# Weighting the attention values in two turns per head group instead of three

## The chip, the cores and the metric

The kernel runs on one core of a Trainium2 chip, as one launch for all 8 batches. The metric is the device time of that launch in microseconds (us). All engines below are of that one core: PE is TensorE, DVE is VectorE, ACT is ScalarE, POOL is GpSimd, SP is SyncE, which only issues DMAs.

## The reference, cut to what matters

The input x is 8 batches of 512 tokens by 128 channels, float32. For each batch:

```
q, k, v = up(x @ W_down)                      # 16 heads of 8; half of q and k rotated
scores  = (q @ k^T) / sqrt(8), causal         # 512 x 512 per head
att     = softmax(scores)
y       = att @ v                             # the product the change reorders
x1      = layernorm(x + y @ Wc)
out     = layernorm(x1 + fp6(x1) @ fp6(W)^T + b)
```

`fp6` divides each run of 32 values by its largest magnitude over 7.5 and rounds to a grid of six-bit floats.

## The kernel before, in words

The tokens of a batch are four blocks of 128 rows, the 16 heads four groups of four. The loop (`all_steps`) runs over batches b, groups g of a batch (group number n = 4b + g), and slots s = 0 to 10. Each engine has its own copy of this loop with its part of the work written into it by hand (slot numbers); engines meet only in semaphores. Every engine takes its instructions in order.

In the slots of group n three stages of three groups run beside each other:

- **Query scores of group n + 2** (`query_scores`, L536 to L565). PE writes scores with queries as rows into the two double banks `sq_ps`, six tiles, two slots to a tile (L558 the product, L562 the causal mask). DVE takes the row maximum of each tile (L875, `query_max`), and PE's tile t + 2 waits for DVE's tile t (L547). POOL splits the maxima into three bf16 parts (L1150 to L1158), PE transposes them in slot 3 ("mT", L508), ACT copies that out (L718), and SP sends it by DMA into rows of `q_stack` (L408), so that the key scores of the next group come out with the maximum subtracted.
- **Key scores of group n** (`key_scores`, L567 to L585). PE writes scores with keys as rows into two banks `sk_ps`, ten tiles, one in each of slots 0 to 9; ACT takes the exponential of each into `probs` (L773). Key tile u waits until exponential u - 2 is done (L572). POOL clears the upper triangle of diagonal blocks: in slots 4 and 8 of the same group for key blocks 0 and 1 (L1167), in slot 1 of the next group for blocks 3 and 2 (L1176, L1180).
- **Values of group n - 1** (`weigh_values`, L591 to L612, called in L628). PE multiplies the cleared probabilities, 128 keys by a range of queries, with the values of one head (`v_aug`, 32 columns) into a strip of 32 partitions of `o_ps`. It runs in three turns: slot 0 key block 0 (queries 0 to 512), slot 3 key block 1 (queries 128 to 512), slot 6 key blocks 3 and 2 (128 and 256 queries); each turn is four heads, so four float32 matmuls for a key block, which the trace records as eight. A turn waits for POOL's clears (L599): two of the group's four ahead of slots 0 and 3, all four ahead of slot 6. After slot 6 of every second group ACT copies `o_ps` out (L767), and PE transposes that in slot 10 (L512).

PE's order within a slot: odd slots and slot 10 begin with the query scores, then the key tile, the turn of values if the slot has one, and one use of the shared bank `misc`; even slots have the key tile, the turn, the `misc` use, and then the query scores (L620 to L633). The uses of `misc` around the change (`misc_uses`, L61): in slot 1 "xqT" in group 0 (L528, copied out by ACT L763), "yT" in group 1 (L517, ACT L760), "projR" in group 2 (L500, ACT L705); in slot 3 "mT" in every group; in slot 5 "ffn" in group 0 (L532, read by DVE L905) and "attn" in group 1 (L523, read by DVE L926). Each waits until the use before it has been taken out of the bank (L496).

ACT has more than the exponentials in slots 0 to 3: in group 1, from batch 2 on, one piece of the output normalisation per slot (L726); in group 2, from batch 1 on, one piece of x1 per slot (L737), and up to batch 5 also "projR" in slot 2. In each slot the exponential is last. From the four pieces of x1 DVE computes the quantisation: amax in slot 4 of group 2 (L935), then scales, division (L944), exponent (L948), two rounding constants (L952, L954), mixed with its row maxima; in group 3 POOL adds and subtracts one constant (L1229, L1233), DVE the other (L959, L963), and DVE takes the smaller in slot 7 (L968).

Of the kernel before, what the change touches and what calls it, by code (L numbers as in the profile page):

```python
# [126 lines left out]
def reached(eng, sem, count):  # L127

    if not isinstance(count, int) or count > 0:
        eng.wait_ge(sem, count)  # L130
# [14 lines left out]
def build(nc, x, xT_dram, downT, up, wc, ffn_w, ffn_b, rotary, out):  # L145
    with ExitStack() as ctx:
# [297 lines left out]
        def _(pe):  # L444

            pe.wait_ge(zeros_set, 2)
            for _ in range(WARM):
                pe.matmul(o_ps[:], ident_bf[:], ident_bf[:].unsqueeze(1).to_broadcast([P, T // P, P]),
                          start=True, stop=True)
# [3 lines left out]
            for i, loaded in enumerate((w_loaded["q"], w_loaded["k"])):  # L453
                pe.wait_ge(loaded, 16)
                up_i = up_sb[:, i * w:(i + 1) * w].rearrange("p (k d h) -> p k d h", k=3, h=2)
                for pair in range(H // 2):
                    mm = pe.matmul(cer[:, :, i, :, 2 * pair:2 * pair + 2],
                                   w_downT[:, i, pair * P:(pair + 1) * P], up_i,
                                   start=True, stop=True, skip_group_check=True)
            mm.then_inc(w_fused, 1)  # L460
            pe.wait_ge(w_fused_sb, 1)
            for i in range(2):
# [5 lines left out]
                if i == 0:  # L468
                    pe.wait_ge(w_loaded["v"], 16)
                    for pair in range(H // 2):  # L470
                        mm = pe.matmul(o_ps[:, 2 * DH * pair:2 * DH * (pair + 1)],
                                       w_downT[:, 2, pair * P:(pair + 1) * P], up_sb[:, 2 * w:],
                                       start=True, stop=True, skip_group_check=True)
# [3 lines left out]
            for t in range(TB):  # L477
                mm = pe.matmul(o_ps[:, t * C:(t + 1) * C], xT[0][:, t * P:(t + 1) * P], w_v[:],
                               start=True, stop=True)
# [105 lines left out]
                mm.then_inc(sk_ready, 1)  # L585


            turns = {0: [(0, 0, 512)], 3: [(1, 128, 512)], 6: [(3, 384, 512), (2, 256, 512)]}
            cleared = {0: 2, 3: 2, 6: 4}

            def weigh_values(n, g, s, b, par):  # L591


                if s == 0:
                    if g % 2 == 0:
                        reached(pe, o_taken, 2 * b + g // 2)
                    if g == 0:
                        pe.wait_ge(bank_taken["v"], b + 1)
                pe.wait_ge(diag_cleared, 4 * n + cleared[s])  # L599
                pr = probs[g % 2]  # L600
                for kb, q0, q1 in turns[s]:
                    for j in range(HG):
                        if kb == 2:
                            p_t = pr[:, HG, 2 * P * j:2 * P * (j + 1)]
                        else:
                            col = (0, T - P, None, T)[kb]
                            p_t = pr[:, j, col + q0:col + q1]
                        mm = pe.matmul(o_ps[VW * j:VW * (j + 1), q0:q1], v_aug[par][:, kb, HG * g + j, :],  # L608
                                       p_t, start=(s == 0 and g % 2 == 0), stop=(s == 6 and g % 2 == 1),
                                       skip_group_check=True)  # L610
                if s == 6:
                    mm.then_inc(o_ready, 1)  # L612

            def first_half(s):
# [2 lines left out]
            def step(b, par):  # L617
                for g in range(GROUPS):
                    n = GROUPS * b + g
                    for s in range(SLOTS):  # L620

                        q_args = (n + 2, g, s, b + (g >= 2), par if g < 2 else 1 - par)
                        if is_group(n + 2) and not first_half(s):
                            query_scores(*q_args)
                        if is_group(n) and s < KTILES:
                            key_scores(n, g, s, par)
                        if is_group(n - 1) and s in turns:
                            weigh_values(n - 1, (g - 1) % GROUPS, s, b if g else b - 1, par if g else 1 - par)  # L628
                        for i, (ug, us, what) in enumerate(misc_uses()):
                            if (ug, us) == (g, s) and use_happens(what, b, g):  # L630
                                use_misc(i, b, par)
                        if is_group(n + 2) and first_half(s):
                            query_scores(*q_args)  # L633
# [698 lines left out]
```

## Time and profile before

| | |
|---|---|
| three runs | 420.32 us median (417.88 to 421.53) |
| the profiled execution | 421.97 us, of which its span 420.4 us |
| PE busy | 365.5 us (87%) |
| DVE busy | 318.1 us (76%) |
| ACT busy | 250.1 us (59%) |
| POOL busy | 232.2 us (55%) |

The span runs from the first to the last instruction; 1.57 us of the profiled execution lie around it. All rows of the trace are of this one execution. The ends of PE's matmuls are modelled, so PE's starts say more than its durations. The chain of waits is followed back from the last instruction of the span to what released each piece; in it, a piece lasts until the next one begins.

### The profile page before, as it was taken

Reading aid. Unit: us, or ns where it says so; the run is one execution under the profiler, and the core shown is the slowest. Engines: PE = TensorE matmul, PEld = TensorE weight load, DVE = VectorE, ACT = ScalarE, POOL = GpSimd, SP = SyncE. Lnnn points to the kernel's source line nnn. Section 1 sums busy time; section 2 is a strip of 40 time slices with the busy share of each in tenths; the row PEclk is TensorE's granted clock in tenths of the full one; section 3 lists DMA queues with packets and bytes.
Section 4 is the critical chain, followed back from the end, with each engine's and each line's share of the span. In section 5 each row is a group of like instructions: output and inputs, shape, how many; then the busy total and the mean of one; then the engine's idle time right before and its main releaser. Section 6 shows DMA issues by size and latency. Waiting matters only on the chain.

```text
span 420.4 us, 8130 instructions
## 1 busy us (share of the span) xinstructions
PE 365.5 (87%) x2859; PEld 188.8 (45%) x2859; DVE 318.1 (76%) x531; ACT 250.1 (59%) x497; POOL 232.2 (55%) x411
## 2 busy tenths in 40 slices
PE   7916997999989999899989998999899999987603
PEld 5413443445544554455445543554445445532302
DVE  3555774667798888978897889788988797856484
ACT  1220174776776678567857786677667666768300
POOL 9700133534377648664876477745785448446561
PEclk9755598999999999999999999999999999999965
DMA  8178347414741375236523654166405700001000
GB/s 242 44 176 187 99 95 182 106 52 94 182 105 53 78 177 131 60 88 151 123 61 88 159 113 101 53 161 142 103 27 141 164 28 26 4 4 51 2 25 25
DMA packets 31704, 40.99 MB, mean 98 GB/s; under 512 B 4128, under 2 KB 28064, under 8 KB 29504
## 3 DMA queue, kind: packets, MB, share of 16 engines
q1 hardware_dynamic: 30832, 39.69, 39.2%
q10 hardware_dynamic: 832, 0.79, 0.8%
q8 instruction: 23, 0.38, 0.4%
q14 instruction: 17, 0.14, 0.1%
HBM read 25.40 MB, written 14.68 MB: 95 GB/s over the span
## 4 chain that ended last, share of the span: by engine, by line
PE 53%; DVE 18%; POOL 10%; issue 6%; DMA 6%; ACT 5%; ACTq 1%; POOLq 0%; SPq 0%; DVEq 0%
PE o_ps L608 12%; PE sq_ps L558 11%; PE sk_ps L583 10%; DVE neg_max L875 9%; PE sq_ps L562 4%; PE misc L500 4%; DMA q_stack<-maxT 3%; POOL r_odd L1233 2%; POOL r_odd L1229 2%; ACT probs L773 2%; PE misc L532 2%; ACT x L737 2%; DVE t_q L968 1%; PE misc L523 1%; DMA k_rows<-e_parts 1%
## 5 line engine op out<-in xcount | busy, mean ns | idle before, releaser
L875 DVE TENSOR_REDUCE neg_max<-sq_ps 128x2 f32<-128x1024 f32 (+2 forms) x192 | 195.2, 1038 | 57.9 <-PE sq_ps L562 56.6
L773 ACT ACTIVATE probs<-sk_ps 128x512 f32<-128x512 f32 x320 | 183.3, 595 | 70.2 <-PE sk_ps L583 66.4
L558 PE MATMUL sq_ps<-k_stack,q_stack 72*128 72x512 bf16 (+3 forms) x512 | 119.4, 314 | 10.8 <-DVE neg_max L875 7.0
L583 PE MATMUL sk_ps<-q_stack,k_stack 128*128 128x512 bf16 (+3 forms) x512 | 116.5, 302 | 8.0 <-ACT probs L773 4.6
L1167 POOL TENSOR_SCALAR_AFFINE_SELECT probs<-probs 128x512 f32<-128x512 f32 x64 | 42.1, 658 | 94.8 <-ACT probs L773 94.8
L608 PE MATMUL o_ps<-probs,v_aug 128*32 128x512 f32 (+3 forms) x1024 | 89.7, 445 | 3.4 <-POOL probs L1180 3.0
L562 PE MATMUL sq_ps<-neg_mask,ident_bf 128*128 128x128 bf16 (+2 forms) x352 | 89.0, 253 | 0.0
L558 PEld LDWEIGHTS sq_ps<-k_stack,q_stack 72*128 72x128 bf16 x512 | 47.0, 100 | 75.8 <-issue 30.5
L583 PEld LDWEIGHTS sk_ps<-q_stack,k_stack 128*128 128x128 bf16 x512 | 42.5, 98 | 50.0 <-ACT probs L773 19.0
L1117 POOL TENSOR_SCALAR max_parts<-neg_max 128x16 bf16<-128x16 f32 x32 | 6.6, 207 | 59.5 <-DVE neg_max L875 59.5
L562 PEld LDWEIGHTS sq_ps<-neg_mask,ident_bf 128*128 128x128 bf16 x352 | 35.7, 101 | 5.6 <-issue 0.3
L608 PEld LDWEIGHTS o_ps<-probs,v_aug 128*32 128x32 f32 x1024 | 22.1, 108 | 29.3 <-issue 18.6
L1176 POOL TENSOR_SCALAR_AFFINE_SELECT probs<-probs 128x512 f32<-128x512 f32 x32 | 23.6, 738 | 0.0
L718 ACT ACTIVATE maxT<-misc 48x128 bf16<-48x128 bf16 x32 | 8.6, 268 | 22.2 <-PE misc L508 22.2
L1180 POOL TENSOR_SCALAR_AFFINE_SELECT probs<-probs 128x512 f32<-128x512 f32 x32 | 20.8, 651 | 0.0
L500 PE MATMUL misc<-xT,w_cer 128*128 128x512 f32 x36 | 19.5, 622 | 0.0
L726 ACT ACTIVATE out_sb<-r,shift,rstd 128x128 f32<-128x128 f32 x28 | 13.4, 487 | 9.5 <-POOL shift L1134 9.5
L737 ACT ACTIVATE x<-r,shift,rstd 128x128 f32<-128x128 f32 x28 | 13.6, 486 | 4.6 <-POOL shift L1134 4.6
L1124 POOL TENSOR_TENSOR rstd<-var_eps,neg_half 128x4 f32<-128x4 f32 x14 | 14.3, 1018 | 1.2
L798 DVE BATCH_NORM_STATS2 stats<-r 128x6 f32<-128x128 f32 x56 | 12.2, 280 | 0.5
L767 ACT ACTIVATE o_sb<-o_ps 128x512 f32<-128x512 f32 x16 | 9.6, 598 | 4.4 <-PE o_ps L608 3.7
L508 PEld LDWEIGHTS misc<-ident_bf,max_parts 128*48 128x48 bf16 x32 | 3.2, 99 | 19.8 <-issue 19.8
(153 smaller groups left out, 425.8 us busy)
## 6 DMA issues: line engine op xcount, KB each, us to landing
k_stack<-k_rows SPq DMA_DIRECT2D x15, 576.0 KB
q_stack<-q_rows SPq DMA_DIRECT2D x45, 192.0 KB
k_rows<-c_parts SPq DMA_DIRECT2D x24, 192.0 KB, 3.3
k_rows<-e_parts SPq DMA_DIRECT2D x21, 192.0 KB, 3.2
xT<-in_xT_dram SPq DMA_DIRECT2D x8, 256.0 KB, 2.9
x_res<-in_x_dram SPq DMA_DIRECT2D x8, 256.0 KB, 3.0
out_dram<-out_sb SPq DMA_DIRECT2D x7, 256.0 KB, 3.7
probs<-in_downT_dram SPq DMA_DIRECT2D x3, 512.0 KB, 5.3
```

The costliest lines, as they stand in the source:

```text
L500: mm = pe.matmul(misc[:], w_cer[:, kind, :], xT[par][:], start=True, stop=True)
L558: pe.matmul(bank[:, i * width:(i + 1) * width], q[0:STACK, h, qb * P:(qb + 1) * P], k[0:STACK, h, 0:width], start=(i == 0), stop=False, sk ...
L562: mm = pe.matmul(diag, ident_bf[:], neg_mask[:, 0:nh, :], start=False, stop=True, skip_group_check=True)
L583: mm = pe.matmul(ps_t[:, col:col + T - kb * P], k[:, h, kb * P:(kb + 1) * P], q[:, h, kb * P:T], start=True, stop=True, skip_group_check=True)
L608: mm = pe.matmul(o_ps[VW * j:VW * (j + 1), q0:q1], v_aug[par][:, kb, HG * g + j, :], p_t, start=(s == 0 and g % 2 == 0), stop=(s == 6 and ...
L737: ins = nc.scalar.activation(x1[:, t, :], r1[:, t, :], ACT.Identity, bias=shift[0][:, t:t + 1], scale=rstd[0][:, t:t + 1])
L773: nc.scalar.activation(probs[g % 2][:, s // 2, half:half + T], sk_ps[s % 2][:], ACT.Exp, scale=SCALE).then_inc(exp_ready, 1)
L875: nc.vector.tensor_reduce(dst, src, AX.X, ALU.max, negate=True).then_inc(sq_taken, 1)
L1124: nc.gpsimd.tensor_tensor(rstd[i][:], var_eps[i][:], neg_half[:], ALU.pow) \
L1167: nc.gpsimd.affine_select(out=d, in_=d, compare_op=ALU.is_ge, fill=0.0, base=0, pattern=[[0, 2], [0, 2], [1, P]], channel_multiplier=-1) \
L1176: nc.gpsimd.affine_select(out=d, in_=d, compare_op=ALU.is_ge, fill=0.0, base=0, pattern=[[0, HG], [1, P]], channel_multiplier=-1) \
L1180: nc.gpsimd.affine_select(out=d, in_=d, compare_op=ALU.is_ge, fill=0.0, base=0, pattern=[[0, HG], [1, P]], channel_multiplier=-1) \
```

## The change

The turn of slot 3 goes away. Its four matmuls (key block 1, queries 128 to 512) are issued in slot 0, behind the four of key block 0. The turn of slot 6 stays. The flags that open and close the accumulation are now read off the key block, and the waits and signals off the first and last turn.

```diff
-            turns = {0: [(0, 0, 512)], 3: [(1, 128, 512)], 6: [(3, 384, 512), (2, 256, 512)]}
-            cleared = {0: 2, 3: 2, 6: 4}
+            turns = {0: [(0, 0, 512), (1, 128, 512)], 6: [(3, 384, 512), (2, 256, 512)]}
+            cleared = {0: 2, 6: 4}
...
-                if s == 0:
+                if s == min(turns):
...
-                                       p_t, start=(s == 0 and g % 2 == 0), stop=(s == 6 and g % 2 == 1),
+                                       p_t, start=(kb == 0 and g % 2 == 0), stop=(kb == 2 and g % 2 == 1),
...
-                if s == 6:
+                if s == max(turns):
                     mm.then_inc(o_ready, 1)
```

## Rows read from the trace of the kernel before

**Rows 1.** The page's chain that ended last, share by engine

```profile
PE 53%; DVE 18%; POOL 10%; issue 6%; DMA 6%; ACT 5%; ACTq 1%; POOLq 0%; SPq 0%; DVEq 0%
```

**Rows 2.** The chain in order of time, batch 4 and tail: start, us, what

```profile
222.79 0.99 PE o_ps L608 x8
...
225.10 0.22 PE sk_ps L583
...
225.98 0.78 PE o_ps L608 x8
...
226.93 0.32 PE sk_ps L583
...
229.30 0.79 PE o_ps L608 x16
...
246.47 0.93 PE misc L500 x2
...
247.43 0.60 ACT r_sb L705
...
249.30 0.70 DVE amax L935
...
256.01 1.55 DVE neg_max L875 x2
...
258.99 1.23 POOL r_odd L1229
...
263.63 1.03 DVE t_q L968
...
266.69 0.99 PE o_ps L608 x8
...
392.17 1.12 PE misc L532 x8
```

**Rows 3.** Timeline of PE: start, us, instruction, idle before and releaser

```profile
224.28 0.38 PE L583 MATMUL sk_ps<-q_stack,k_stack 128*128 128x384 bf16 x2
...
226.86 0.39 PE L583 MATMUL sk_ps<-q_stack,k_stack 128*128 128x512 bf16 x1
...
235.37 0.38 PE L583 MATMUL sk_ps<-q_stack,k_stack 128*128 128x384 bf16 x2
...
237.95 0.39 PE L583 MATMUL sk_ps<-q_stack,k_stack 128*128 128x512 bf16 x1
...
257.02 0.39 PE L558 MATMUL sq_ps<-k_stack,q_stack 72*128 72x512 bf16 x1 [0.68 <-DVE neg_max L875]
...
333.42 0.38 PE L583 MATMUL sk_ps<-q_stack,k_stack 128*128 128x384 bf16 x2
333.99 0.39 PE L583 MATMUL sk_ps<-q_stack,k_stack 128*128 128x512 bf16 x1 [0.19 <-ACT probs L773]
```

**Rows 4.** Timeline of ACT, same columns

```profile
224.69 0.60 ACT L773 ACTIVATE probs<-sk_ps 128x512 f32<-128x512 f32 x1 [1.25 <-PE sk_ps L583]
225.19 0.59 ACT L763 ACTIVATE xqT<-misc 128x512 f32<-128x512 f32 x1
225.67 1.09 ACT L773 ACTIVATE probs<-sk_ps 128x512 f32<-128x512 f32 x2
...
235.78 0.60 ACT L773 ACTIVATE probs<-sk_ps 128x512 f32<-128x512 f32 x1
...
236.66 0.58 ACT L760 ACTIVATE yT<-misc 128x512 f32<-128x512 f32 x1
237.14 0.59 ACT L773 ACTIVATE probs<-sk_ps 128x512 f32<-128x512 f32 x1
...
333.36 0.58 ACT L773 ACTIVATE probs<-sk_ps 128x512 f32<-128x512 f32 x1
...
334.22 0.58 ACT L773 ACTIVATE probs<-sk_ps 128x512 f32<-128x512 f32 x1
...
391.43 0.60 ACT L763 ACTIVATE xqT<-misc 128x512 f32<-128x512 f32 x1 [1.55 <-PE misc L528]
```

## The prediction

> **What bounds the kernel now.** I read three views in this order: the chain that ended last (first by engine, then in order of time), the timeline of PE around the turns, and the timeline of ACT beside it. By engine the chain is more than half PE, then DVE and POOL [rows 1]. That average hides the point, so the chain in order of time comes next. From batch 1 on it has one pattern per batch; batch 4 stands for it, from 222.79 to 266.69, so 43.90 us, and batches 2 to 5 repeat it [rows 2]. Its groups 0 and 1 are nothing but PE, every matmul in program order, all three turns among them. In group 2 PE holds the chain only up to "projR" in slot 1 (246.47). Then it goes to ACT (projR's copy at 247.43, then the last pieces of x1), from there to DVE (amax at 249.30), and it stays on DVE to the end of the group (256.01) without a gap. In group 3 it is on POOL (258.99), then DVE (263.63), then back on PE at the next batch's slot 0 [rows 2]. So a group pays for PE's time in groups 0 and 1, in group 2 only for what lies ahead of projR, and in group 3 not at all.
>
> The second thing to see is where ACT stands. In slots 1 to 4 of group 0, exponential 1 starts 0.41 after key tile 1 does (224.28 to 224.69, with ACT idle before it), and ACT then runs without a gap: the xqT copy at 225.19, exponential 2 at 225.67 [rows 3, 4]. Group 1 has the same 0.41 (235.37 to 235.78), and between exponentials 1 and 2 two pieces more [rows 3, 4]. PE's key tile 4 waits for exponential 2. Where it waits for ACT, a key tile starts 0.05 after the exponential's end (333.36 + 0.58 = 333.94, tile at 333.99) [rows 3, 4].
>
> **What the change removes, part by part.** The turn of slot 3 costs 0.78 in the chain, and the first wide key tile behind it takes 0.32, where the same tile takes 0.22 with none just ahead (225.98, 226.93 and 225.10 in [rows 2]). So 0.78 + 0.10 = 0.88 leaves slot 3, with one wait (for the two clears that slot 0 has already waited for: nothing).
>
> **What it adds.** Slot 0 gets the same 384 columns for four heads, behind the 512 it has. The price follows from two rows. The slot-0 turn with 512 columns costs 0.99, the slot-3 turn with 384 costs 0.78 [rows 2]: 0.21 per 128 columns, 0.63 to 0.64 for 384. And slot 6, which already puts two key blocks (128 + 256 columns) into one turn, costs 0.79, no more than 384 columns in one piece [rows 2], so a second block in a turn pays only its columns. The bounds are 0.63 and the full 0.88; I take 0.64. No wait is added: block 1 needs the clears that slot 0 waits for anyway.
>
> On PE alone each group gains 0.88 - 0.64 = 0.24. With 32 groups that would be 7.7 us.
>
> **What it moves.** The 0.64 now stands ahead of everything PE does in slots 0 to 3: query tiles 0 and 1, key tiles 1 to 3, and the misc use of slot 1. All of that is 0.64 late, and is only paid back after slot 3, if PE can then run ahead. No DMA and no other engine's instruction changes place.
>
> *Group 0, batches 2 to 7.* Key tile 1 sets exponential 1 and with it ACT's gapless run, so exponential 2 is 0.64 late. It ended at 225.67 + 0.60 = 226.27, plus 0.05 for the signal 226.32; key tile 4 started at 226.86 [rows 3, 4]. The slack is 0.54, and PE, which would come 0.24 early, has to wait: 0.64 - 0.54 = **+0.10** instead of -0.24. Behind tile 4 the group runs on as before. Batch 1's group 1, with only the yT copy on ACT, is built like it: seven in all, **+0.7**. Bounds: -0.24 (if ACT catches up) to +0.64 each.
>
> *Group 1, batches 2 to 7.* The same, but ACT has two output pieces more in the run. Exponential 2 ends at 237.14 + 0.59 = 237.73, with the signal 237.78; key tile 4 starts at 237.95 [rows 3, 4]. The slack is 0.17, so **+0.47**, six times **+2.8**. Bounds as above.
>
> *Group 2, batches 1 to 5.* projR is 0.64 later, so is ACT's copy, which is the chain, and so are the last pieces of x1, amax and the whole run of DVE [rows 2]. What is saved in slot 3 comes behind projR, where PE is not the bound. **+0.64**, five times **+3.2**. Bounds: 0.4 (if the order of ACT gives some back) to 0.64.
>
> *Group 2, batch 6.* There is no projR; only exponential 1 stands in front of the last pieces. It starts at 334.22, and by the 0.41 above key tile 1 (333.42) would allow 333.83 [rows 3, 4]. Slack 0.39, **+0.25**; bounds 0 to 0.64.
>
> *Group 3, batches 1 to 6.* The longer turn of slot 0 is followed by a query tile that sits 0.68 waiting for DVE [rows 3], and DVE is late by as much as everything else. The 0.64 fits into that wait: **0**. That cover is thin (0.04); without it each group would cost up to 0.64, though even then the chain here is POOL's and DVE's [rows 2]. The gain of slot 3 is worth nothing here, for the same reason.
>
> *The tail.* The last group's values run after all scores. There the slot-3 turn hides ACT's xqT copy (391.43 + 0.60 = 392.03) from the product that needs it, at 392.17 [rows 2, 4]. After the change transposes and copy are 0.64 later with nothing to hide the copy: 392.03 + 0.64 + 0.05 = 392.72, **+0.55**. Bounds -0.24 to 0.64.
>
> *The six others* (batch 0's three, batch 1's group 0, batch 7's groups 2 and 3) I take at 0: they have the same late exponentials against the same shorter slot 3. Bounds -0.24 to +0.64 each, -1.5 to +3.8 together.
>
> **Sum.** 0.7 + 2.8 + 3.2 + 0.25 + 0.55 = +7.5 us, on the profiled 421.97: 429.5. The median of the runs shown, 420.32, lies 1.65 lower, so I forecast 420.32 + 7.5 = 427.8, slower by 1.8%.
>
> **The rivals.** *PE is the bound everywhere (faster).* Every group keeps its 0.24: 7.7 us less, 412.6. For it speaks PE's share of the chain [rows 1]; against it that in groups 2 and 3 the chain is not on PE [rows 2], and that key tile 4 stands just behind ACT [rows 3, 4]. It decides if ACT catches up 0.64 in slots 1 to 4. The saving in it is that of a mode change: the turns use tiles of 128x32, all around them 128x128. The Trainium skill (TensorEngine Tiling (Array Packing), Tiling Modes) says that changing the tiling mode, not just the tile, drains TensorE; one pair of changes less per group then favours the change. The trace agrees: 0.32 against 0.22 behind a turn [rows 2].
>
> *ACT catches up in groups 0 and 1, but projR stays late (no change).* 13 groups of -0.24 are -3.1, group 2 +3.2 and +0.25, the tail +0.55: +0.9, so 421.2. For it: ACT is busy for little more than half of the span; against it: in exactly these slots it has no gap [rows 4].
>
> *The moved columns cost more than columns (slower still).* If block 1 in slot 0 pays 0.88 instead of 0.64, every late start grows by 0.24: 19 places add 4.6, so 432.4. The slot-6 turn speaks against it [rows 2].
>
> **How the numbers follow.** A measurement of this kernel tells about 1% (4.2 us) from no change. My forecast has 0.70, PE-bound everywhere 0.06, no change 0.17, slower still 0.07. Of my forecast's own spread (424 to 431) a small part, 0.04, lies within 1%. So faster 0.06, same 0.21, slower 0.73. The range leaves out the faster rival and the far end of the slower one: 421 to 432.
>
> **What would show it.** In the changed profile the slot-0 turn should stand as 16 records over about 1.63 us, and no turn between key tile 3 and mT. In groups 0 and 1 key tile 4 should be named as waiting for ACT, and the chain should pass through exponentials there. amax in group 2 should stand 0.6 further behind slot 0. The period of batches 2 to 5 should grow from 43.9 to about 45.1. I am wrong if PE stays without a wait from slot 0 to slot 10 in groups 0 and 1 (first rival), if the period stays at 43.9 (second), or if the merged turn takes nearer 1.9 (third).

## The result, and the profile after

| | median of the runs | lowest to highest |
|---|---|---|
| before | 420.88 us (4 runs) | 417.88 to 421.53 |
| after | 429.31 us (4 runs) | 427.05 to 431.2 |

The ratio after to before is 1.0194, with a 95% interval of 1.0153 to 1.0236. The kernel became 1.9% slower; 427.8 us was forecast. The profiled execution of after took 427.05 us, its span 425.5 us, against 421.97 and 420.4 before. All ratios here compare executions in the chip's normal state, and of all that are reported only two of e6's ten (427.62 and 429.56 us) were in a slower one.

The timeline of PE in the kernel after, around the turns of groups 0 to 3 of batch 4 and in the tail (start, us, instruction, idle time before it and what ended it):

```profile
222.43 1.71 PE L608 MATMUL o_ps<-probs,v_aug 128*32 128x512 f32 x16
...
226.68 0.39 PE L583 MATMUL sk_ps<-q_stack,k_stack 128*128 128x512 bf16 x1 [0.17 <-ACT probs L773]
...
233.62 1.71 PE L608 MATMUL o_ps<-probs,v_aug 128*32 128x512 f32 x16
...
237.85 0.22 PE L508 MATMUL misc<-ident_bf,max_parts 128*48 128x128 bf16 x1 [0.32 <-ACT yT L760]
238.25 0.39 PE L583 MATMUL sk_ps<-q_stack,k_stack 128*128 128x512 bf16 x1 [0.18 <-ACT probs L773]
...
244.83 1.71 PE L608 MATMUL o_ps<-probs,v_aug 128*32 128x512 f32 x16
...
249.89 0.39 PE L583 MATMUL sk_ps<-q_stack,k_stack 128*128 128x512 bf16 x1 [0.51 <-ACT probs L773]
...
251.39 0.39 PE L583 MATMUL sk_ps<-q_stack,k_stack 128*128 128x512 bf16 x1 [0.23 <-ACT probs L773]
...
256.21 1.71 PE L608 MATMUL o_ps<-probs,v_aug 128*32 128x512 f32 x16
257.96 0.39 PE L558 MATMUL sq_ps<-k_stack,q_stack 72*128 72x512 bf16 x1
...
262.83 0.86 PE L608 MATMUL o_ps<-probs,v_aug 128*32 128x128 f32 x16 [1.09 <-POOL probs L1180]
...
396.36 1.13 PE L532 MATMUL misc<-ffn_wT,xqT 128*128 128x128 f32 x8 [0.78 <-ACT xqT L763]
```

And the slot-6 turn of group 3 in the kernel before:

```profile
261.91 0.86 PE L608 MATMUL o_ps<-probs,v_aug 128*32 128x128 f32 x16 [0.50 <-POOL probs L1180]
```

The slot-0 turn now has 16 records. In groups 0 and 1 three waits are new, each with a name. Key tile 4 of group 0 (226.68) and of group 1 (238.25) waits for an exponential, where it had no wait before (226.86 and 237.95 in [rows 3]), and mT in group 1 waits for ACT's copy of yT. In group 2 two key tiles wait for exponentials (249.89, 251.39). In group 3 the 0.68 that the query tile waited for DVE [rows 3] is gone: the longer turn fills it (257.96, no wait). What slot 3 gives back there is spent on another wait: the slot-6 turn waits 1.09 for POOL's clears where it waited 0.50, and starts as far behind the slot-0 turn as before (262.83 - 256.21 = 6.62 against 261.91 - 255.27 = 6.64). In the tail the ffn product waits 0.78 for the xqT copy that the slot-3 turn used to hide.

The timeline of ACT in the kernel after, same columns, groups 0, 1 and 2 of the same batch:

```profile
225.05 0.60 ACT L773 ACTIVATE probs<-sk_ps 128x512 f32<-128x512 f32 x1 [1.90 <-PE sk_ps L583]
225.55 0.59 ACT L763 ACTIVATE xqT<-misc 128x512 f32<-128x512 f32 x1
226.02 1.09 ACT L773 ACTIVATE probs<-sk_ps 128x512 f32<-128x512 f32 x2
...
236.24 0.60 ACT L773 ACTIVATE probs<-sk_ps 128x512 f32<-128x512 f32 x1 [0.78 <-PE sk_ps L583]
...
237.60 0.59 ACT L773 ACTIVATE probs<-sk_ps 128x512 f32<-128x512 f32 x1
...
248.37 0.60 ACT L705 ACTIVATE r_sb<-misc 128x512 f32<-128x512 f32 x1 [0.32 <-PE misc L500]
```

The wait for exponential 1 in group 0 grew from 1.25 [rows 4] to 1.90, by 0.65: ACT starts its run late by the columns that were added to slot 0, and from there it has no gap to make them up. It is in the same order as before, just later.

The page's chain that ended last in the kernel after, share by engine:

```profile
PE 56%; ACT 12%; DVE 11%; POOL 10%; issue 5%; DMA 4%; ACTq 1%; POOLq 0%; SPq 0%; DVEq 0%
```

And the same chain in order of time, batch 4 (start, us, what):

```profile
225.05 0.60 ACT probs L773
...
237.60 0.60 ACT probs L773
...
244.90 1.64 PE o_ps L608 x16
...
247.42 0.93 PE misc L500 x2
...
248.37 0.60 ACT r_sb L705
...
251.47 1.28 POOL e_sin L1213
...
252.83 1.80 POOL e_rot L1219
...
255.18 0.59 ACT probs L773
...
256.28 1.64 PE o_ps L608 x16
...
260.24 0.32 PE sk_ps L583
```

Against [rows 1] ACT's share went from 5% to 12% and DVE's from 18% to 11%. That is no sign of a slower ACT. In groups 0 and 1 the chain now passes through exponentials and a copy (225.05, 237.60), as the prediction said it would; that is 3.07 of the 4.79 us that ACT has more in the chain of batch 4. And in group 2 it leaves ACT by POOL's e_sin and e_rot instead of DVE's amax, which is where DVE's share went. Both paths come behind projR's copy on ACT and both moved by the same 0.64: DVE's amax starts 250.24 - 244.83 = 5.41 behind the turn, against 249.30 - 244.53 = 4.77 before, and ACT's copy of e_rot's result 254.65 - 244.83 = 9.82 against 253.71 - 244.53 = 9.18. Two paths that end almost together can change places in the chain without either being worth more; shares of the chain are to be read with that in mind.

**The period as the measure.** All kernels here were compared by the times from one slot-0 turn to the next on PE (starts in the timeline), since in batches 2 to 5 those repeat to 0.02 us in all but a few places (group 1 in batch 5 of after, 11.28, and in batch 2 of e1, 12.07; groups 2 and 3 of e4), whereas whole executions of one kernel scatter by up to 5.6 us (the kernel before, run beside e1 to e4: 419.71 to 425.29). Batch 4, in us:

| kernel | group 0 | group 1 | group 2 | group 3 | period |
|---|---|---|---|---|---|
| before | 11.09 | 10.72 | 10.74 | 11.35 | 43.90 |
| after | 11.19 | 11.21 | 11.38 | 11.33 | 45.11 |
| after less before | +0.10 | +0.49 | +0.64 | -0.02 | +1.21 |
| forecast | +0.10 | +0.47 | +0.64 | 0 | +1.21 |

### The profile page after: what moved, and what is told of

Same layout as the page of the kernel before. It is cut to its first block, busy times and chain, and to the rows that moved or that the text cites. A ratio compares the mean times of both kernels' runs of the same rounds, so it can differ in the third digit from the quotient of the medians.

```text
span 425.5 us, 8130 instructions
## 1 busy us (share of the span) xinstructions
PE 363.0 (85%) x2859; PEld 191.3 (45%) x2859; DVE 317.8 (75%) x531; ACT 246.2 (58%) x497; POOL 231.8 (54%) x411
## 4 chain that ended last, share of the span: by engine, by line
PE 56%; ACT 12%; DVE 11%; POOL 10%; issue 5%; DMA 4%; ACTq 1%; POOLq 0%; SPq 0%; DVEq 0%
PE o_ps L608 15%; PE sq_ps L558 12%; PE sk_ps L583 11%; ACT probs L773 6%; DVE neg_max L875 5%; PE sq_ps L562 5%; PE misc L500 4%; POOL r_odd L1233 2%; POOL e_rot L1219 2%; PE misc L532 2%; PE misc L523 2%; POOL e_sin L1213 2%; DMA q_stack<-maxT 2%; DVE t_q L968 1%; DMA k_rows<-e_parts 1%
## 5 line engine op out<-in xcount | busy, mean ns | idle before, releaser
L608 PE MATMUL o_ps<-probs,v_aug 128*32 128x512 f32 (+3 forms) x1024 | 82.2, 439 | 6.4 <-POOL probs L1180 6.0
L583 PEld LDWEIGHTS sk_ps<-q_stack,k_stack 128*128 128x128 bf16 x512 | 41.6, 98 | 57.9 <-ACT probs L773 28.6
L608 PEld LDWEIGHTS o_ps<-probs,v_aug 128*32 128x32 f32 x1024 | 25.4, 109 | 44.7 <-issue 33.0
L726 ACT ACTIVATE out_sb<-r,shift,rstd 128x128 f32<-128x128 f32 x28 | 13.4, 488 | 9.5 <-POOL shift L1134 9.5
L671 ACT ACTIVATE v_aug<-misc 128x256 f32<-128x256 f32 x14 | 4.6, 381 | 13.7 <-PE misc L503 13.7
```

The costliest lines, as they stand in the source:

```text
L583: mm = pe.matmul(ps_t[:, col:col + T - kb * P], k[:, h, kb * P:(kb + 1) * P], q[:, h, kb * P:T], start=True, stop=True, skip_group_check=True)
```

## The experiments

All seven compute the whole reference. Each diff is against the kernel after. Their ratios stand against the kernel before on the same chip (median 421.75 us for e1 to e4, 421.28 us for e5 to e7).

**e1: the merged turn in group 2 of each batch only; three turns elsewhere.**

```diff
-            turns = {0: [(0, 0, 512), (1, 128, 512)], 6: [(3, 384, 512), (2, 256, 512)]}
+            two = {0: [(0, 0, 512), (1, 128, 512)], 6: [(3, 384, 512), (2, 256, 512)]}
+            three = {0: [(0, 0, 512)], 3: [(1, 128, 512)], 6: [(3, 384, 512), (2, 256, 512)]}
+            by_group = [two if g in (2,) else three for g in range(GROUPS)]
...
-                        if is_group(n - 1) and s in turns:
+                        if is_group(n - 1) and s in by_group[g]:
```

> Two turns only where the loop is in group 2 of a batch, three turns elsewhere. Late-start theory (the merged turn makes everything behind it in slots 0 to 3 late by 0.64, and a group pays what its ACT run and projR cannot absorb): the period of batches 2 to 5 goes from 43.90 to 44.54, all of it in group 2; the whole time +3.4 us (424.3). Even-price theory (each merged turn costs the same wherever it stands, a quarter of the 1.21 per batch): 44.20, +2.1 us.

**e2: the same with `g in (0, 1)`: merged in groups 0 and 1 and in the tail.**

```diff
-            by_group = [two if g in (2,) else three for g in range(GROUPS)]
+            by_group = [two if g in (0, 1) else three for g in range(GROUPS)]
```

> Two turns only where the loop is in groups 0 and 1 of a batch (and in the tail), three turns in groups 2 and 3. Late-start theory: period 44.47, of which 0.10 in group 0 and 0.47 in group 1; the whole time +4.0 us with the tail's 0.55 (424.9). Even-price theory: 44.50, but 0.30 in each of the two groups.

Measured, batch 4: e1 11.09, 10.72, 11.39, 11.33, period 44.53; e2 11.19, 11.21, 10.74, 11.35, period 44.49. Times: e1 426.02 us, ratio 1.0089 (1.0049 to 1.013); e2 426.26 us, ratio 1.0109 (1.0039 to 1.0179). Each group pays for its own turn and for nothing else, and the two parts, +0.63 and +0.59, add up to 1.22, where the whole is +1.21. That refutes the theory of an even price per turn, which had 44.20 for e1 and 0.30 in each group of e2. So the loss has two places of about equal weight. e2 also refutes the rival in which ACT catches up and only projR is late: that one had groups 0 and 1 gaining. In e1's profile group 1 of batch 2 took 12.07, with three turns in it: key tile 0 of the next group waited 1.49 there for a DMA into `q_stack`. That wait is no part of the +0.63, which batches 3 to 5 show alike.

**e3 and e7: ACT's pieces of the output in group 1 (L726) are taken out of slots 0 to 3.** The forecast put two more pieces of ACT's between exponentials 1 and 2 than in group 0, and so explained +0.47 there against +0.10. There is one more: of the two pieces in that place in group 1, yT's copy has its like in group 0's copy of xqT, and the other is the output piece of slot 2.

```diff
-                        if g == 1 and s < TB and is_batch(b - 2):
+                        if g == 1 and 5 <= s < 5 + TB and is_batch(b - 2):
-                            t = s
+                            t = s - 5
```

That is e3; e7 has 4 in place of 5.

> The changed kernel with ACT's four output pieces of group 1 (L726) in slots 5 to 8 instead of 0 to 3, so that the ACT run between exponentials 1 and 2 is one piece (0.38) shorter. Late-start theory: key tile 4 of group 1 comes 0.37 earlier after slot 0, the period goes from 45.11 to 44.74, the whole time 2.2 us below the changed kernel. Even-price theory, or one in which the wait is for the empty slot 3 as such: 45.11, no difference.

> The changed kernel with ACT's four output pieces of group 1 in slots 4 to 7: as in the run with slots 5 to 8, key tile 4 of group 1 comes 4.25 behind the slot-0 turn instead of 4.63, but no piece stands in slot 8 beside the copy of projC, so the next group's key tile 0 should not wait for exponential 8. Late-start theory: group 1 10.84 instead of 11.21, period 44.74. If the gain is lost again: 45.1.

The timeline of PE in e3:

```profile
239.90 0.39 PE L583 MATMUL sk_ps<-q_stack,k_stack 128*128 128x512 bf16 x1 [0.18 <-ACT probs L773]
...
246.56 0.38 PE L583 MATMUL sk_ps<-q_stack,k_stack 128*128 128x512 bf16 x1 [0.54 <-ACT probs L773]
```

And in e7:

```profile
235.23 1.71 PE L608 MATMUL o_ps<-probs,v_aug 128*32 128x512 f32 x16
...
239.48 0.39 PE L583 MATMUL sk_ps<-q_stack,k_stack 128*128 128x512 bf16 x1 [0.18 <-ACT probs L773]
...
245.76 0.38 PE L583 MATMUL sk_ps<-q_stack,k_stack 128*128 128x512 bf16 x1 [0.16 <-ACT probs L773]
```

e7 hit: group 1 is 10.83, the period 44.74, the time 427.07 us, ratio 1.0122 (1.0083 to 1.016). Key tile 4 comes 239.48 - 235.23 = 4.25 behind the turn, against 238.25 - 233.62 = 4.63 after, so that one piece costs 0.38 there, and without it group 1 pays +0.11 instead of +0.49. The same move with three turns was not run; there key tile 4 waits for nothing (237.95 in [rows 3]). e3 missed: key tile 4 gained the same 0.38, yet group 1 stayed at 11.22 and the period at 45.12 (428.63 us, ratio 1.0165, 1.0109 to 1.0222). In slot 8 a moved piece comes behind another copy of ACT's (projC's, L709), exponential 8 is late, and the next group's key tile 0 (246.56) waits 0.54 for it. A gain in the middle of a group had turned into a wait at its end. One slot earlier (e7) the same tile waits 0.16.

**e4: the merged turn in slot 3 instead of slot 0.** Then nothing in slots 0 to 3 is late.

```diff
-            turns = {0: [(0, 0, 512), (1, 128, 512)], 6: [(3, 384, 512), (2, 256, 512)]}
-            cleared = {0: 2, 6: 4}
+            turns = {3: [(0, 0, 512), (1, 128, 512)], 6: [(3, 384, 512), (2, 256, 512)]}
+            cleared = {3: 2, 6: 4}
```

> Two turns as in the change, but key blocks 0 and 1 both in slot 3, none in slot 0. Late-start theory: nothing in slots 0 to 3 is late; groups 0 and 1 keep the whole 0.24 of a saved turn, group 2 gets projR's copy 0.33 earlier (then ACT's own order binds), group 3 nothing: period 43.09, the tail 0.85 shorter, the whole time 6.5 us below the kernel before (414.4). Theory that two turns cost more than three by themselves: period 45.1, 429.

The timeline of PE in e4:

```profile
216.02 0.40 PE L558 MATMUL sq_ps<-k_stack,q_stack 72*128 72x128 bf16 x4 [0.66 <-DVE neg_max L875]
...
218.85 0.39 PE L558 MATMUL sq_ps<-k_stack,q_stack 72*128 72x512 bf16 x1 [1.56 <-DVE neg_max L875]
...
266.24 3.15 PE L608 MATMUL o_ps<-probs,v_aug 128*32 128x512 f32 x16
```

It missed widely, on the far side: 438.59 us, ratio 1.0388 (1.0318 to 1.0458), period 46.87 in batch 4 and 45.24 in batches 3 and 5. The expectation had asked what waits behind the turn and not what waits beside it. In slot 1 PE's query tile waits until DVE is through with the group's row maxima; the turn in slot 0 stood in that time. Without it PE waits 1.56 in group 3 (218.85), where it waited 0.68 [rows 3], and in groups 0 and 1 DVE waits 2.05 for the tile behind the one long turn, where it waited 1.19 before. The ordinary period, 45.24, lies near the 45.1 of the rival by which two turns cost more than three by themselves; the named waits speak against that reading, and so does e6 below, where three turns lose too. Part of batch 4's loss is the clock: the turn at 266.24 took 3.15 instead of 1.71, and those 1.44 are what its group 3 has over the same group of batch 3 (11.62 against 10.18, counted here from the turn in slot 3). The windows of e4 (from : to, length, then busy time and count of PE, its weight loads, DVE, ACT, POOL, then PE's granted clock, DMA share, GB/s):

```profile
262.00:266.00 4.00, 2.40 (x17) 1.08 (x15) 3.93 (x9) 1.53 (x3) 0.87 (x5) 0.97 0.54 126
266.00:270.00 4.00, 4.00 (x23) 1.07 (x22) 3.47 (x4) 1.11 (x4) 4.00 (x5) 0.60 0.00 0
```

PE had stood still for much of the first stretch, and the next was granted 0.60, so most of it ran at the lower of the two levels (1.2 of 2.4 GHz). The wait alone doesn't decide it: behind the same 1.56 in batch 3 (218.85) the turn took its 1.71.

**e5: block 1 goes to slot 6 instead, so slot 3 is emptied and slot 0 stays short.** It takes the late start away and leaves the missing cover.

```diff
-            turns = {0: [(0, 0, 512), (1, 128, 512)], 6: [(3, 384, 512), (2, 256, 512)]}
+            turns = {0: [(0, 0, 512)], 6: [(1, 128, 512), (3, 384, 512), (2, 256, 512)]}
```

> Two turns, key block 1 joined to blocks 3 and 2 in slot 6; slot 0 as before the change, so nothing in slots 0 to 3 starts late. If a group pays because slot 3 no longer gives ACT time (key tile 4 must wait for exponential 2 whichever way the turn went), the cost in groups 0 and 1 is the same as in the change: 0.88 leaves slot 3, 0.34 and 0.71 of it come back as waiting, 0.64 is added in slot 6: +0.10 and +0.47; in groups 2 and 3 the query tiles behind the longer slot 6 come late for DVE, some 0.35 each: period 45.2. If only the late start in slots 0 to 3 costs, groups 0 to 2 keep the 0.24 of a saved turn or stay as they were: 43.4 to 43.9.

The timeline of PE in e5:

```profile
226.38 0.39 PE L583 MATMUL sk_ps<-q_stack,k_stack 128*128 128x512 bf16 x1 [0.18 <-ACT probs L773]
...
237.93 0.39 PE L583 MATMUL sk_ps<-q_stack,k_stack 128*128 128x512 bf16 x1 [0.18 <-ACT probs L773]
...
262.94 1.50 PE L608 MATMUL o_ps<-probs,v_aug 128*32 128x384 f32 x24 [1.10 <-POOL probs L1180]
```

Measured 11.16, 11.22, 10.90, 12.10, period 45.38, against 45.2 expected: 431.64 us, ratio 1.0222 (1.0165 to 1.028). The rival (43.4 to 43.9) is refuted. In groups 0 and 1 the loss is the same as in the kernel after (+0.07 and +0.50 against +0.10 and +0.49), though nothing stands ahead of exponential 1 that was not there before: PE reaches key tile 4 early, waits for ACT there, and pays the columns in slot 6. So it makes no difference in these groups whether the columns go ahead or behind; key tile 4 is tied to ACT, and only what PE does while ACT works is free. The other two groups were mis-sized against each other, +0.16 and +0.75 where +0.35 each was expected. projR is not late here. In group 3 PE waits 1.10 at slot 6 for POOL's clears, so that turn starts when POOL allows it, 262.94 - 256.06 = 6.88 behind the slot-0 turn against 6.64 before; and its 384 added columns, standing behind that wait, have nothing to fill: from its start to the next slot-0 turn it is 5.22 against 4.71.

**e6: three turns again, but block 1 in slot 2 instead of slot 3.**

```diff
-            turns = {0: [(0, 0, 512), (1, 128, 512)], 6: [(3, 384, 512), (2, 256, 512)]}
-            cleared = {0: 2, 6: 4}
+            turns = {0: [(0, 0, 512)], 2: [(1, 128, 512)], 6: [(3, 384, 512), (2, 256, 512)]}
+            cleared = {0: 2, 2: 2, 6: 4}
```

> Three turns, with key block 1 in slot 2 behind key tile 2 instead of slot 3. Exponentials 1 and 2 and projR are then on time, and PE has the same cover between key tiles 2 and 4: groups 0 and 1 unchanged (11.09 and 10.72). In group 2 query tile 1 comes 0.88 late to DVE, whose row maximum of it stands ahead of amax: +0.66. Period 44.56. If lateness hurt only through the exponentials and projR, 43.90.

The chain in order of time in the kernel before and then in e6, slots 2 and 3 of group 0:

```profile
225.32 0.17 PE sq_ps L558
```

```profile
227.37 0.27 PE sq_ps L558
...
228.31 0.32 PE sk_ps L583
```

The timeline of DVE and POOL in the kernel before and then in e6, group 2:

```profile
251.88 0.68 DVE L944 TENSOR_TENSOR t_q<-x,mx_inv 128x512 f32<-128x512 f32 x1
...
251.89 1.79 POOL L1219 TENSOR_TENSOR e_rot<-e_cos,e_sin 128x512 f32<-128x512 f32 x1
```

```profile
250.44 0.96 DVE L875 TENSOR_REDUCE neg_max<-sq_ps 128x2 f32<-128x768 f32 x1 [1.46 <-PE sq_ps L562]
251.32 0.68 DVE L935 TENSOR_REDUCE amax<-x 128x16 f32<-128x512 f32 x1
...
253.42 1.27 POOL L1219 TENSOR_TENSOR e_rot<-e_cos,e_sin 128x512 f32<-128x512 f32 x1
...
253.49 1.75 DVE L944 TENSOR_TENSOR t_q<-x,mx_inv 128x512 f32<-128x512 f32 x1
```

Measured 11.19, 10.82, 11.62, 10.84, period 44.47 against 44.56 expected: 424.1 us, ratio 1.0047 (1.0014 to 1.0079). The total came close by luck, since the split was wrong: groups 0 and 1 pay +0.10 each where nothing was expected, group 2 pays +0.88, and group 3 gives 0.51 back.

The +0.10 is on PE. The query tile behind the turn takes 0.27 where it took 0.17 with no turn ahead of it (227.37 against 225.32), and the wide key tile behind mT keeps its 0.32 (228.31), although no turn stands in slot 3 any more.

In group 2 no projR is late. DVE idles 1.46 for the row-maximum tile ahead of amax, and amax starts 251.32 - 246.00 = 5.32 behind the slot-0 turn, 0.55 later than before. But DVE makes most of that up: the division (L944) starts 253.49 - 246.00 = 7.49 behind it, against 251.88 - 244.53 = 7.35. Then it takes 1.75 instead of 0.68, the row maxima behind it are late by 1.22, and PE's query tile at 256.43 waits 1.34 for DVE. The division began 0.07 behind POOL's e_rot, where before the change it began 0.01 ahead of it and e_rot was the longer one. So it is in batches 2 to 5 of all nine kernels: where the division begins with e_rot or up to 0.02 ahead (seven kernels), it takes 0.67 or 0.68 and e_rot 1.78 to 1.80; where e_rot begins first (e6 by 0.07, e4 by some 0.36), e_rot takes 1.27 and the division ends 0.55 behind e_rot's end. By these times the one that begins second is held up by the other, though no run changed their order alone. So a delay of 0.14 us that turns the order round costs group 2 most of its +0.88, and not the late amax by itself.

With the full count of turns, and one turn only one slot from its place, the kernel still loses: it is the place that counts.

## Why the prediction was right, and where it was off

**Right, and shown.**

- *The price of the merged turn.* 1.64 in the chain (244.90), forecast 1.63, against 0.99 and 0.78 for the two turns [rows 2]. The rival by which the moved columns pay 0.88 is refuted: it needed about 1.9.
- *The saving on PE is there, but never reaches the end.* Two turns in one cost 1.64 where two cost 0.99 + 0.78 = 1.77. The rival built on the saving (412.6 us) fails since a turn is also cover.
- *Groups 0 and 1*: +0.10 and +0.49 against +0.10 and +0.47. Shown by the named waits, by e2 alone, and by e7, which takes the output pieces away and makes group 1 like group 0. e5 adds a sharper form: the late start is one way to lose the cover of slot 3; emptying slot 3 by itself does the same.
- *Group 2*: +0.64 as forecast, shown alone by e1. *Group 3*: -0.02 against 0. The wait of 0.68 is filled by the turn, and what slot 3 gives back is lost again at POOL's clears (262.83).
- *Group 2 of batch 6*: +0.27 against +0.25; the whole of batch 6 gives +0.84, against 0.10 + 0.47 + 0.25 = +0.82. *Batch 7*: +0.60 against 0.10 + 0.47 + 0 = +0.57. *The tail*: from the last slot-0 turn to the first transpose of its output 5.24 became 5.80, +0.56 against +0.55.

Over batches 1 to 7 the kernel after takes 304.57 us where before takes 297.59: +6.98. The terms of the sum without the tail are 0.7 + 2.8 + 3.2 + 0.25 = 6.95.

**Off, though small.**

- *The 0.10 counted for slot 3.* The prediction took 0.88 out of slot 3, of which 0.10 was for the wide key tile behind the turn. Only 0.78 leaves. That tile stands behind mT and takes 0.32 with no turn ahead too (260.24 in the kernel after, 228.31 in e6). The Trainium skill (TensorEngine Tiling (Array Packing), Tiling Modes) says that changing the tiling mode drains TensorE. The trace agrees, with about 0.10 us where e6 puts a turn between tiles 128 columns wide (0.27 against 0.17). But mT's tiles are 128x48, so slot 3 leaves the wide tiles with or without the turn. PE saves 1.77 - 1.64 = 0.13 a group and not 0.24. The forecast's sum does not use the 0.24; the two rivals with a gain in them do, and with 0.13 they come to some 416.2 and 422.6 instead of 412.6 and 421.2.
- *The route in group 2.* The prediction had DVE's amax as what sets the end there. In the profile after the chain goes by POOL's e_sin and e_rot. The size did not change, since both come behind projR's copy on ACT and both moved by 0.64. On PE the last wait ahead of group 3's slot-0 turn was on that route already before: key tile 0 waits 0.17 for an exponential behind ACT's copy of e_rot's result (254.97 before, 255.91 after). In e6 it is DVE's route that PE waits for (256.43).
- *Single groups.* Batch 1's group 1 was counted at +0.10 and paid nothing (10.90 before, 10.89 after). Batch 0's three groups were taken at 0; their share can't be told from the start's own scatter.
- *The ends of the span, taken at 0.* Batch 1 begins at 88.72 us in the profile after, at 92.06 before: -3.34. Of it, -1.17 is there at the first turn: ahead of all turns PE waited 1.55 for a DMA into `q_stack`, where it waited 2.79 before. A second such wait, ahead of the turn in group 2 of batch 0, is 1.78 instead of 2.36 (-0.60 up to that turn), and the group behind it took 10.14 instead of 11.70 (-1.56), at a higher granted clock. From the last turn's transpose to the end it is 26.41 against 25.51: +0.90. Nothing here shows either end to be the change's. The windows of the kernel before and then of after, columns as above, show the clock in the same work:

```profile
70.00:74.00 4.00, 3.86 (x16) 1.26 (x17) 0.41 (x1) 0.60 (x1) 2.74 (x6) 0.57 0.79 170
...
394.90:399.10 4.20, 2.44 (x16) 1.77 (x16) 2.84 (x13) 1.65 (x4) 1.60 (x4) 1.00 0.02 4
```

```profile
68.60:72.20 3.60, 3.60 (x26) 1.34 (x26) 1.10 (x1) 1.20 (x2) 2.95 (x6) 1.00 0.82 182
...
399.10:403.80 4.70, 3.57 (x16) 2.63 (x16) 2.55 (x12) 1.65 (x4) 1.59 (x4) 0.70 0.02 3
```

PE was granted 0.57 in one profile and 1.00 in the other at the start, and the other way round at the end. The four parts (start, batches 1 to 7, tail, end) sum to the span: -3.34 + 6.98 + 0.56 + 0.90 = +5.10 = 425.5 - 420.4. The medians differ by more, 8.43. In the nine kernels profiled batch 1 begins anywhere from 87.51 to 93.49 us, in no order that follows the turns; why the DMAs land when they do was not settled. So of the 8.43 some 7.5 are shown as the change's by the repeating part and the tail; the last 0.9 lies in what a median of four can miss.

**Still open**: a version faster than before was not found. Block 1 in slot 0, 2 or 6, or both blocks in slot 3, all lose to the three turns in slots 0, 3 and 6 (ratios 1.0194, 1.0047, 1.0222, 1.0388).

## What to carry to other kernels

A short piece of work between two waits on an engine that runs in order is paid for by what it hides, so before merging such pieces to save their fixed cost, ask of each place which engine is working meanwhile: here DVE at slot 0, ACT at slot 3, POOL's clears at slot 6. Work out a moved duration against the slack at the next instruction that waits for another engine (0.64 less 0.54, 0.64 less 0.17), and stop there; that gave the size of each of batch 4's groups to 0.02 us. Where single executions scatter by more than the effect, compare the period of the repeating part, group by group, and let one experiment change one group.

## What was not expected of the hardware

The slot-0 turn of 16 records took 1.71 in the timeline in most places and 3.15 in e4 at 266.24, behind a stretch in which PE was busy for 2.40 of 4.00 us. That happened in batches 2 and 4 (periods 46.84 and 46.87) and not in 3 and 5 (45.24 and 45.23), with the same waits of 1.56 or 1.57 in each. So emptying a slot can cost twice, once for the wait and once, in some batches, for what runs behind it. In the ordinary batches of the kernel after, whose longest wait on PE is the 1.09 at slot 6 of group 3, the merged turn stayed at 1.71.

The other surprise is in e6: the same instruction takes 0.68 or 1.75 us on VectorE (L944), and another 1.79 or 1.27 on GpSimd (L1219), by which of the two begins first.
